# An earlier slot for wide values and a mid-slot place for MLP projections among narrow quads

## What was changed

The four parts of the values of a wide item are projected and copied in slots FIRST-1 to FIRST+2 in place of FIRST to FIRST+3. An MLP item whose slot has a narrow quad on either side (there are four: slots 25 and 29 for two MLP items of layer 0, slot 100 for the last gated one of layer 2, slot 121 for the first of layer 3) has its first projection and gelu one slot later, its second one too, and both stand in the middle of the slot's list: on TensorE behind the scores and the turned scores, on ScalarE behind the exponents. The norm of these items is turned in the same slot as before. `shared`, which says where ScalarE shifts the last two of a narrow quad's eight score blocks, goes by the slot of the gelu and leaves out the first two narrow slots behind wide ones. `back_early` now holds for all plain wide quads.

```diff
--- before.py
+++ after.py
@@ -107,8 +107,18 @@
 TAIL_DOWN = {ITEMS - 3: SLOTS + 5, ITEMS - 2: SLOTS + 6, ITEMS - 1: SLOTS + 6}
 
 
+def mlp_slot(i):
+    return attention_out_slot(i - PAIRS) + (3 if GLU[layer_of(i)] else 2)
+
+
+def among_narrow(i):
+
+
+    return is_mlp(i) and i not in TAIL_UP and {mlp_slot(i) - 1, mlp_slot(i) + 1} <= set(NARROW_NO)
+
+
 def up_slot(i):
-    return TAIL_UP.get(i, attention_out_slot(i - PAIRS) + (3 if GLU[layer_of(i)] else 2))
+    return TAIL_UP.get(i, mlp_slot(i) + among_narrow(i))
 
 
 def down_slot(i):
@@ -126,7 +136,7 @@
 
 
 def norm_slot(i):
-    return TAIL_NORM.get(i, up_slot(i)) if is_mlp(i) else FIRST[i] - lead(i) - 1
+    return TAIL_NORM.get(i, mlp_slot(i)) if is_mlp(i) else FIRST[i] - lead(i) - 1
 
 
 def out_slot(i):
@@ -151,7 +161,9 @@
 
 
 def wide_v_at(n):
-    return [(i, part) for i in WIDE_ITEMS for part in range(4) if FIRST[i] + part == n]
+
+
+    return [(i, part) for i in WIDE_ITEMS for part in range(4) if FIRST[i] + part - 1 == n]
 
 
 def narrow_v_at(n):
@@ -169,12 +181,12 @@
 
 def shared(n):
 
-    return n in NARROW_NO and not ups_at(n - 1)
+    return n in NARROW_NO and not gelus_at(n - 1) and n - 2 not in WIDE_NO
 
 
 def back_early(n):
 
-    return n in PLAIN_NO and n + 2 in PLAIN_NO
+    return n in PLAIN_NO
 
 
 def ups_at(n):
@@ -193,6 +205,14 @@
 
 def outs_at(n):
     return [i for i in ATT_ITEMS if out_slot(i) == n]
+
+
+def results_at(n):
+
+    early = [i for i in downs_at(n) if among_narrow(i)]
+    late = [i for i in downs_at(n) if i not in early]
+
+    return early + (late + outs_at(n) if n in NARROW_NO else outs_at(n) + late)
 
 
 PAIR_NO = numbered(n for n in sorted(QUAD) if pair_end(n))
@@ -201,11 +221,11 @@
 PROBS_OF = {n: max((m for m in QUAD if m < n and PROBS_AT[m] == PROBS_AT[n]), default=None) for n in QUAD}
 SHARED_NO = numbered(n for n in sorted(QUAD) if shared(n))
 LAST, LAST_ITEM = max(QUAD), max(NARROW_ITEMS)
-OUT_ORDER = [i for n in range(START, END) for i in outs_at(n) + downs_at(n)]
+OUT_ORDER = [i for n in range(START, END) for i in results_at(n)]
 OUT_NO = numbered(OUT_ORDER)
 
 NORM_NO = numbered(list(range(PAIRS)) + [i + PAIRS for n in range(START, END) for i in late_stats_at(n) + [
-    j for j in outs_at(n) + downs_at(n) if stats_slot(j) == n] if i + PAIRS < ITEMS])
+    j for j in results_at(n) if stats_slot(j) == n] if i + PAIRS < ITEMS])
 NORMT_NO = numbered(i for n in range(START, END) for i in early_norms_at(n) + norms_at(n))
 
 CTX_TURN_AT = {4 + p: p for p in range(PAIRS)}
@@ -254,6 +274,15 @@
             done = dve = max(dve, pe) + BY_VECTOR[key[0]]
         for r in at:
             there[r], free[r] = key, done
+
+    def place_up(n, i):
+        nonlocal act
+        if n in QUAD:
+            act += TABLES
+        for u in range(F if i in GLU_MLP else 2):
+            place(("up", i, u))
+        if n in QUAD:
+            act += TABLES
 
     place(("mod", 0))
     for n in range(START, END):
@@ -289,6 +318,12 @@
         if pair_end(n - 2):
             pe = max(pe, probs[n - 2])
             place(("heads8", n - 2))
+        for i in results_at(n):
+            if among_narrow(i):
+                place(("out", i))
+        for i in ups_at(n):
+            if among_narrow(i):
+                place_up(n, i)
         if n in MOD_AT:
             place(("mod", MOD_AT[n]))
         if n in CTX_TURN_AT:
@@ -314,15 +349,12 @@
             place(("v", i, part))
         for i in narrow_v_at(n):
             place(("v8", i))
-        for i in outs_at(n) + downs_at(n):
-            place(("out", i))
+        for i in results_at(n):
+            if not among_narrow(i):
+                place(("out", i))
         for i in ups_at(n):
-            if n in QUAD:
-                act += TABLES
-            for u in range(F if i in GLU_MLP else 2):
-                place(("up", i, u))
-            if n in QUAD:
-                act += TABLES
+            if not among_narrow(i):
+                place_up(n, i)
     return places
 
 
@@ -734,7 +766,7 @@
                         add_bias(i)
                 if n in CTX_SCALE_AT:
                     normalize_ctx(CTX_SCALE_AT[n])
-                for i in late_stats_at(n) + outs_at(n) + downs_at(n):
+                for i in late_stats_at(n) + results_at(n):
                     if i + PAIRS < ITEMS and stats_slot(i) == n:
                         normalize(i + PAIRS)
                         add_bias(i + PAIRS)
@@ -897,6 +929,9 @@
                     modulate(i)
                 if pair_end(n - 2) and n - 2 != LAST:
                     copy_heads8(n - 2)
+                for i in gelus_at(n):
+                    if among_narrow(i):
+                        gelu(i)
                 if n == min(CTX_NORM_AT):
                     act.wait_ge(rest_loaded, 16)
                 if n in CTX_TURN_AT:
@@ -914,7 +949,8 @@
                 for i, part in wide_v_at(n):
                     take_v(i, part)
                 for i in gelus_at(n):
-                    gelu(i)
+                    if not among_narrow(i):
+                        gelu(i)
 
         @block.vector
         def _(dve):
@@ -1394,6 +1430,12 @@
                     turn_norm(i)
                 if pair_end(n - 2):
                     apply_probs8(n - 2)
+                for i in results_at(n):
+                    if among_narrow(i):
+                        mlp_down(i)
+                for i in ups_at(n):
+                    if among_narrow(i):
+                        mlp_up(i)
                 if n in MOD_AT:
                     project_mods(MOD_AT[n])
                 if n in CTX_TURN_AT:
@@ -1419,12 +1461,14 @@
                     project_v(i, part)
                 for i in narrow_v_at(n):
                     project_v8(i)
-                for i in outs_at(n):
-                    project_out(i)
-                for i in downs_at(n):
-                    mlp_down(i)
+                for i in results_at(n):
+                    if not is_mlp(i):
+                        project_out(i)
+                    elif not among_narrow(i):
+                        mlp_down(i)
                 for i in ups_at(n):
-                    mlp_up(i)
+                    if not among_narrow(i):
+                        mlp_up(i)
 
 
 def pack_weights(inputs):
```

## What the kernel has to compute

```python
def _attn(xq, ctx, wq, wkv, wo, bo):
    q = _heads(xq @ wq)
    k, v = jnp.split(ctx @ wkv, 2, axis=-1)
    ...
    q = _rope(q, sq, cq)
    k = _rope(k, sk, ck)
    sim = jnp.einsum('bhnd,bhmd->bhnm', q, k) * DH ** (-0.5)
    a = jax.nn.softmax(sim, axis=-1)
    o = jnp.einsum('bhnm,bhmd->bhnd', a, v)
    ...
    return o @ wo + bo
attn_in = _adaln(x, cond, ln1_w, ln1_b, g1_w, g1_b, b1_w, b1_b)
x = _attn(attn_in, attn_in, sa_wq, sa_wkv, sa_wo, sa_bo) + x
cross_in = _adaln(x, cond, ln1_w, ln1_b, g1_w, g1_b, b1_w, b1_b)
ctx_n = _ln(context, ca_lnc_w, ca_lnc_b)
x = _attn(cross_in, ctx_n, ca_wq, ca_wkv, ca_wo, ca_bo) + x
ffn_in = _adaln(x, cond, ln2_w, ln2_b, g2_w, g2_b, b2_w, b2_b)
h = jax.nn.gelu(ffn_in @ ff_w1 + ff_b1, approximate=False)
x = h @ ff_w2 + ff_b2 + x
```

## Where the time went without the edit

| | before |
|---|---|
| median of 3 runs | 776.42 us (771.56 to 777.71) |
| profiled execution, its own time | 772.02 us |
| profiled execution, span | 770.0 us |
| PE busy | 709.8 us (92%) |
| DVE busy | 508.9 us (66%) |
| ACT busy | 437.6 us (57%) |
| POOL busy | 371.2 us (48%) |
| PE busy from 180 to 200 us (layer 1) | 19.97 us |
| PE busy from 450 to 500 us (layer 2) | 49.12 us |
| PE busy from 90 to 120 us (layer 0) | 24.12 us |
| PE busy from 690 to 720 us (layer 3) | 25.97 us |
| chain that ended last, shares | PE 75%, DVE 12%, ACT 4%, POOL 4%, issue 3%, DMA 1% |

### Its profile

The page is one execution under the profiler, slowest core; times in us unless marked ns, Lnnn a source line. Parts: engine busy times, 40 slices in busy tenths (PEclk is TensorE's granted clock), DMA queues, the critical chain, the costliest instruction groups (busy, mean ns, idle before and its releaser), DMA issues.

```text
span 770.0 us, 24274 instructions
## 1 busy us (share of the span) xinstructions
PE 709.8 (92%) x10130; PEld 585.1 (76%) x10130; DVE 508.9 (66%) x823; ACT 437.6 (57%) x942; POOL 371.2 (48%) x569
## 2 busy tenths in 40 slices
PE   8988978899999999999999999999999978888877
PEld 7766767688787787888788877887887867776666
DVE  5679867676787887877445545555445555889671
ACT  3657776556544544746557355545465564677854
POOL 5254647999999899799211301100102314253332
PEclk9799999999999999999999999999999999999999
DMA  8420000000000020000003000000000000000000
GB/s 315 175 111 3 3 2 1 3 2 2 2 3 2 2 111 2 2 3 3 1 2 111 3 1 3 2 2 2 2 1 3 2 2 2 3 3 2 3 9 21
DMA packets 5675, 17.73 MB, mean 23 GB/s; under 512 B 1472, under 2 KB 3776, under 8 KB 4800
## 3 DMA queue, kind: packets, MB, share of 16 engines
q1 hardware_dynamic: 5568, 16.18, 5.6%
HBM read 15.65 MB, written 0.52 MB: 21 GB/s over the span
## 4 chain that ended last, share of the span: by engine, by line
PE 75%; DVE 12%; ACT 4%; POOL 4%; issue 3%; DMA 1%; SPq 0%; POOLq 0%; ACTq 0%; DVEq 0%
PE ps L1181 9%; PE ps L1365 9%; PE ps L1297 8%; PE ps L1341 7%; PE ps L1298 7%; PE ps L1210 6%; DVE top L976 6%; PE ps L1147 5%; PE ps L1166 5%; PE ps L1156 4%; DVE shifted L989 4%; PE ps L1233 4%; PE ps L1246 3%; PE ps L1322 3%; PE ps L1196 2%
## 5 line engine op out<-in xcount | busy, mean ns | idle before, releaser
L775 ACT ACTIVATE probsT<-ps 128x512 f32<-128x512 f32 x216 | 121.9, 597 | 251.0 <-PE ps L1210 247.8
L976 DVE TENSOR_REDUCE top<-ps 128x8 f32<-128x1024 f32 x128 | 156.4, 1222 | 35.5 <-PE ps L1147 21.8
L640 POOL TENSOR_TENSOR var_eps<-mean_var,epsilon 128x2 f32<-128x2 f32 x48 | 9.4, 196 | 312.4 <-DVE mean_var L932 312.4
L989 DVE TENSOR_TENSOR shifted<-ps,top 128x1024 f32<-128x1024 f32 (+1 forms) x128 | 141.0, 1101 | 4.4
L698 POOL TENSOR_TENSOR qk<-unrotated,small_sb 128x512 f32<-128x512 f32 x64 | 102.7, 1624 | 14.7 <-ACT unrotated L854 14.4
L1181 PEld LDWEIGHTS ps<-v,probsT 128*64 128x64 f32 x2048 | 65.4, 137 | 43.6 <-issue 31.4
L1210 PE MATMUL ps<-small_sb,shifted 64*128 64x64 f32 x2048 | 90.4, 229 | 1.2 <-issue 0.7
L1210 PEld LDWEIGHTS ps<-small_sb,shifted 64*128 64x128 f32 x2048 | 76.4, 140 | 13.2 <-issue 2.6
L1068 DVE TENSOR_TENSOR xs<-ps,xs 128x256 f32<-128x256 f32 x48 | 20.3, 423 | 99.4 <-PE ps L1365 74.1
L1181 PE MATMUL ps<-v,probsT 128*64 128x65 f32 x2048 | 73.8, 224 | 11.7 <-ACT v L881 10.3
L704 POOL TENSOR_TENSOR qk<-by_cos,qk 128x512 f32<-128x512 f32 x64 | 82.2, 1304 | 0.0
(11 more groups left out here) (123 smaller groups left out, 1318.3 us busy)
## 6 DMA issues: line engine op xcount, KB each, us to landing
wide_w<-weights_dram SPq DMA_DIRECT2D x4, 2048.0 KB, 8.8
w_sb<-weights_dram SPq DMA_DIRECT2D x3, 512.0 KB, 12.6
wide_w<-mod_w_dram SPq DMA_DIRECT2D x1, 1408.0 KB, 10.7
small_sb<-small_dram SPq DMA_DIRECT2D x1, 1233.5 KB, 7.7
w_sb<-weights_dram SPq DMA_DIRECT2D x4, 256.0 KB, 11.6
w_sb<-weights_dram SPq DMA_DIRECT2D x1, 768.0 KB, 14.0
xs<-x_dram SPq DMA_DIRECT2D x4, 128.0 KB, 3.4
out_dram<-xs SPq DMA_DIRECT2D x4, 128.0 KB, 1.8
```

What stands on the lines that cost most here:

```text
L775: nc.scalar.activation(probsT[PROBS_AT[n]][:, :, HALF * half:HALF * half + HALF], ring(("turned", n, half)).rearrange("p (j n) -> p j n", ...
L976: nc.vector.tensor_reduce(top[k % 2][:].rearrange("p (h b) -> p h b", h=banks), score_blocks(n), AX.X, ALU.max, negate=True).then_inc(top_ ...
L989: nc.vector.tensor_tensor(shifted[k % 2][:, 0:some * each, :].rearrange("p (h b) m -> p h b m", b=each), score_blocks(n)[:, 0:some], top[k ...
```

## A guess before measuring

TensorE was taken to bound the kernel from 143 to 600 us, sharing the limit with VectorE among narrow quads. The sum 9 + 5 - 3 - 1, about 10 us off 776.4, gave 766 us, range 758 to 774.

## On the chip

Change in run time: -1.4%.

| | before | with the change |
|---|---|---|
| median | 775.17 us (4 runs, 771.56 to 777.71) | 763.56 us (4 runs, 763.02 to 766.39) |
| ratio to before, 95% interval | | 0.9861 (0.9812 to 0.991) |
| profiled execution, span | 770.0 us | 761.5 us |
| PE busy | 709.8 us | 708.9 us |

A forecast was written before the change was run, and what follows sets the result against it.

The forecast's parts named there:

- the values: Wide layers, 143 to 600 us: TensorE's 9.4 us of waits for ScalarE's value copy nearly all come back, 8 to 9.5 us.
- the moved MLP items: Among narrow quads: waits ahead of both projections mostly go, 1 to 1.5 us for each of four items, 5 us.
- the start of layer 1: Two layer 0 items' second projections come later; TensorE waits 1 to 2 us twice for norms, 2 to 3 us lost.
- the place where layer 2 meets layer 3: Start of layer 3: VectorE's extra shifting costs under 1 us, entered as a loss of 1 in the sum.
- The rival that the prediction called the strongest: Start of layer 1: late norms and gelu ahead of copies lose 10 us and more, time 780 us; slower given 0.06.

## Looking back

### Why the prediction was right

The forecast was a fall of about 10 us to 766 us, in a range of 758 to 774. Measured were 763.56 us beside 775.17 and a ratio of 0.9861; the profiled spans differ by 8.5 us. Direction and size held. The main cause was named rightly, but the smaller terms were not: by the slots of the traces the values gave 10.9 us (9 in the sum), the moved MLP items 2.8 us (5 in the sum), the start of layer 1 lost 10.0 us (3 in the sum), and the place where layer 2 meets layer 3 gave 3.6 us besides its value wait (a loss of 1 in the sum). Another 0.9 us comes from slots 0 to 25, where nothing was changed. That these misses nearly cancel is luck.

**The main cause of the measured time: the values of wide items are projected a slot ahead.** The prediction said that TensorE is the path in the wide layers, that 9.4 us of its idle time there are waits for a value copied too late, and that 8 to 9.5 us come back. With this one line alone the kernel went from 773.18 to 763.1 us, as fast as the whole change, and its trace is 11.2 us shorter between slots 34 and 98 (layers 1 and 2 and the first slots of layer 3), where 12 waits of 0.86 us on average had stood. Of TensorE's waits for a copied value, 10.3 us before, nothing is left. The term was somewhat small: the 11 waits that it counted, 9.4 us, gave 10.0 us, and a twelfth behind 600 us gave 1.2 us. The rest of the change gave nothing on the whole: between slots 25 and 124 the kernel with the values alone takes 625.3 us, that with the whole change 629.5 us.

**Five microseconds from four MLP items.** The prediction let each of the four moved items save 1 to 1.5 us of waiting ahead of its two projections. Three of the four gave something, 0.8 us in slots 25 to 28, 1.4 us in slots 98 to 104 and 0.6 us in slots 121 to 124, together 2.8 us. The wait ahead of the first projection went (0.84 to 0 us); the one ahead of the second only shrank (1.17 to 0.83 us), and the next norm took some of it back (0.55 us).

**Two to three microseconds lost to late norms at the start of layer 1.** This is the step that failed. The waits for the two late norms came to what was forecast, 0.55 and 2.42 us where 2 to 3 us were expected for both, and a wait of 2.12 us for another norm went away; so they are not the loss. That was 10.0 us in slots 28 to 34, the end of layer 0 and the start of layer 1 (50.85 us instead of 40.81), and all of it hangs on the one item of slot 29: with that item put back, the stretch takes 40.45 us and the kernel 756.8 us instead of 763.6. The sum counted only TensorE's wait for a norm. It left out that gelu with its table load (1.28 + 1.57 us on ScalarE) now stands ahead of the copies of q and k in the slot that feeds the rotation; that VectorE, waiting 3.55 us for those copies, holds back a divide whose ring place TensorE needs, a wait of 3.20 us; that the second projection, now ahead of the projections of q and k, holds back their copies and with them the residual, a wait of 1.70 us; and that TensorE ran at 1.2 GHz for some 7 us from inside the 3.20 us wait on and for some 10 us behind the 1.70 us one, where the kernel before had one such stretch of 3 to 4 us. Moving gelu behind the copies alone gave 4.4 us of it back; the other 6.0 us stayed with the item's later slot, and which of its waits they belong to was not shown. The rival that the prediction called the strongest, late norms and gelu ahead of the copies that feed the rotation with a loss of 10 us and more, named this path and its size. The time did not end at its 780 us because the values gave their gain all the same: without them the change took 779.8 us.

**The three slots where layer 2 meets layer 3.** The prediction had no term for them but under 1 us lost to VectorE's shifting. They (slots 95 to 98) became 4.8 us shorter: 1.2 us are a value wait, 2.9 us are slot 97. There the output projection of the last wide item stood behind a 1.30 us wait for its last copied heads and ran 5.44 us, partly at 1.2 GHz; it runs 3.74 us at 2.4 GHz now. Two parts of the change do this, and either would have been enough: the earlier turning of the last heads (8.99 us for the slot by itself) and the second MLP projection put ahead of the output (8.39 us by itself). The remaining 0.7 us were not traced to a cause, and the shifting's own cost was not measured by itself. This gain was not foreseen; with the values' 1.9 us above their term it is what kept the total near the forecast, although the loss at layer 1 was forecast at under a third of its size.

### What to carry to other kernels

Where one engine is the path, a wait on a copy made at the end of the slot before was worth its full length (10.3 us of such waits, 11.2 us gained), and one line that moved the producer a slot ahead collected it. Moving a burst of ScalarE work (gelu with a table switch) is another matter: look at what stands behind it in the same list, as the copies behind it feed two other engines, and an in-order engine kept waiting for them also holds back the freeing of buffers that have nothing to do with them. Move such work only in the slots where nothing behind it is urgent; here three of four places gained 2.8 us together and the fourth cost 10.4 us.

### What the runs showed of the hardware that was not expected

A wait's price on TensorE is not its idle time alone. The slot with a wait of 1.30 us ahead of the output projection (slot 97) became 2.9 us shorter when the wait went; in the kernel before, the granted clock in that stretch was 0.79 against 1.00 on either side:

```profile
622.00:630.00 8.00, 6.49 (x72) 5.18 (x66) 4.28 (x7) 6.75 (x14) 0.00 (x0) 1.00 0.01 2
630.00:638.00 8.00, 6.33 (x69) 5.75 (x65) 3.26 (x4) 2.87 (x7) 0.00 (x0) 0.79 0.00 0
638.00:646.00 8.00, 6.94 (x101) 5.99 (x103) 4.98 (x13) 2.44 (x6) 4.49 (x12) 1.00 0.01 2
```

Not every wait does this: with gelu behind the copies, the clock stayed at 1.00 behind a wait of 2.13 us for a norm. Such falls also come and go between kernels whose instructions there are the same. In slot 25 one kernel ran at a clock of 0.65 (the first line, with only slot 97 changed) where the changed kernel stayed at 1.00 (the second):

```profile
102.00:106.00 4.00, 4.00 (x68) 2.90 (x64) 2.40 (x3) 2.97 (x8) 0.71 (x1) 0.65 0.02 4
```
```profile
98.00:102.00 4.00, 3.79 (x84) 2.86 (x84) 3.05 (x6) 2.64 (x8) 1.20 (x3) 1.00 0.02 4
```

The first took 1.5 us more for that slot. Slots 0 to 25, with the same instructions in all eight kernels, took between 87.2 and 90.1 us, and what follows slot 124 took 33.2 us in five of them and 35.5 to 35.8 in three. So two kernels of this study, the one with the earlier turning of heads undone and the one with the order of slot 97 undone, lay 3.5 and 4.9 us above the changed one in their medians, though their edits moved under 1 us in the slots that they touched. Executions of one kernel also differ: with the item of slot 29 put back, two took 755.8 and 755.9 us at a mean granted clock of 0.991, two took 757.8 and 758.3 us at 0.986. But all seven executions of the kernel with the order of slot 97 undone (767.0 to 770.5 us) were slower than all four of the changed one (763.0 to 766.4 us), so the offset is not that of a single execution. What brings it is left open; a difference of that size was read from the slots and not from the total.
